# A decoder layer on eight cores: the last tile's experts in four banks, and a new order of all engines' work

### What does this kernel compute?

```python
x = x + attn(layernorm(x))           # qkv = x @ w_qkv + b_qkv, rotation of q and k by head, softmax, @ w_fc + b_fc
c = ctx * ctx                        # r_t = 0.9 * r_(t-1) + c_t along the sequence
x = x + layernorm(x) * r
h = layernorm(x)
sel = argmax(relu(h @ W1 + b1) @ W2 + b2)
x = x + sum over e of (sel == e) * (h @ expert_W[e] + expert_b[e])
```

### What was edited?

Tile 3's experts are computed in four products of 256 columns in four banks, in the order 2 and 3, 0 and 1, 6 and 7, 4 and 5. ScalarE masks experts 2, 3 and 6, GpSimd sums them (`sum_two`, `sum_three`), and VectorE picks 0, 1, 4 and 5, adds GpSimd's sum, and picks 7 into the output. `sum_late` is gone. On GpSimd, the clear of V comes behind two smaller ones, the clears of `shift_sb` and `eb_all` wait for the first normalisation, and the clears for the FFN's tiles come behind the expert biases. x's tiles 2 and 3 are loaded earlier. The products of zeros before the end are gone, and the others are 16, 3, 4, 2, 4, 2 in place of 16, 2, 3, 9, 2. The banks are given out anew and the work of each engine through attention is put in another order.

```diff
 BANKS = {
...
-    "y0": (2, 5, 1, 2),
-    "y1": (1, 7, 6, 3),
+    "y0": (5, 3, 2),
+    "y1": (2, 6, 7),
+    "z0": (4,),
+    "z1": (5,),
+    "z2": (1,),
+    "z3": (6,),
 }
...
             sp.dma_start(b_sb[0:1, :], row(b_qkv[0:2 * P])).then_inc(b_in, 16)
+            sp.dma_start(X[:, 2, :], x_t[2]).then_inc(x_in[2], 16)
+            sp.dma_start(X[:, 3, :], x_t[3]).then_inc(x_in[3], 16)
             sp.dma_start(lower_sb[:, :], lower).then_inc(lower_in, 16)
             sp.dma_start(b_cut[:, 0:CUT_QK], cut(b_qkv[0:2 * P], CUT_QK)).then_inc(cut_in, 16)
             sp.dma_start(b_cut[:, CUT_QK:], cut(b_fc, CUT - CUT_QK)).then_inc(cut_in, 16)
-            sp.dma_start(X[:, 2, :], x_t[2]).then_inc(x_in[2], 16)
-            sp.dma_start(X[:, 3, :], x_t[3]).then_inc(x_in[3], 16)
...
-            v_room(0)
             run_room(0)
             v_ones(0)
+            v_room(0)
             pool.wait_ge(S["mean1"], 1)
             root(1, 0)
+            pool.wait_ge(S["norm1"], 1)
             shift_room(0)
             eb_room(0)
             pool.wait_ge(S["mean1"], 2)
             root(1, 1)
+            pool.wait_ge(S["mean1"], 3)
+            root(1, 2)
             pool.wait_ge(lower_in, 16)
             pool.wait_ge(cut_in, 32)
             b_above0(0)
...
+            pool.wait_ge(S["scale_one3"], 1)
+            sum_two(3)
+            pool.wait_ge(S["late_sum"], 3)
             pool.wait_ge(S["pick3"], 3)
-            pool.wait_ge(S["late_sum"], 3)
             add3(2)
+            pool.wait_ge(S["sum_two"], 1)
+            pool.wait_ge(S["scale_one6"], 1)
+            sum_three(3)
```

VectorE's part at the start, before tile 3's division and at the end, then ScalarE's end, and TensorE's expert stage:

```diff
             mean(1, 1)
-            dve.wait_ge(S["root1"], 2)
-            norm1(1)
             dve.wait_ge(x_in[2], 16)
             stats(1, 2)
...
             mean(1, 3)
+            dve.wait_ge(S["root1"], 2)
+            norm1(1)
+            dve.wait_ge(S["root1"], 3)
+            norm1(2)
...
             stats(3, 0)
-            dve.wait_ge(S["project_out"], 3)
-            stats(2, 2)
             dve.wait_ge(S["weigh_low"], 4)
             invert(3)
...
             norm3(0)
+            dve.wait_ge(S["project_out"], 3)
+            stats(2, 2)
...
+            dve.wait_ge(S["two_experts0"], 1)
+            pick_one(0, 3, x2, run_a)
             dve.wait_ge(S["pick2"], 3)
             pick(3, 2)
+            dve.wait_ge(S["pick_one0"], 1)
+            pick_one(1, 3, run_a, run_a)
+            dve.wait_ge(S["pick_one1"], 1)
+            dve.wait_ge(S["two_experts2"], 1)
+            pick_one(4, 3, run_a, run_a)
+            dve.wait_ge(S["pick_one4"], 1)
+            pick_one(5, 3, run_a, run_a)
+            dve.wait_ge(S["sum_three"], 1)
+            dve.wait_ge(S["pick_one5"], 1)
+            add_scaled(3)
+            dve.wait_ge(S["add_scaled"], 1)
+            pick_one(7, 3, run_b, O)
...
-            scale_late(3, 1)
+            act.wait_ge(S["two_experts1"], 1)
+            scale_one(0, 2, 3)
+            scale_one(1, 3, 3)
+            act.wait_ge(S["two_experts3"], 1)
+            scale_one(2, 6, 3)
...
+            def two_experts(i, t):
+
+                z = bank(f"z{i}", 0)[:, 0:2 * P]
+                mm(z, ones_rows[:, :], eb_all[:, 2 * P * i:2 * P * i + 2 * P], start=True, stop=False)
+                mm(z, x3T[:, t, :], ew_sb[:, 2 * i:2 * i + 2, :].rearrange("p e n -> p (e n)"), start=False,
+                   stop=True).then_inc(S[f"two_experts{i}"], 1)
...
-            experts(0, 1)
+            hidden(1)
             pe.wait_ge(S["norm3"], 3)
             turn_x3(2)
-            hidden(1)
             experts(1, 1)
             pe.wait_ge(S["relu"], 2)
             logits(1)
+            pe.wait_ge(S["copy_x3T"], 3)
             hidden(2)
             pe.wait_ge(S["norm3"], 4)
             turn_x3(3)
-            experts(1, 2)
-            pe.wait_ge(S["copy_x3T"], 4)
-            hidden(3)
+            experts(0, 1)
             pe.wait_ge(S["relu"], 3)
             logits(2)
-            experts(0, 2)
+            hidden(3)
+            experts(1, 2)
             pe.wait_ge(S["relu"], 4)
             logits(3)
-            experts(0, 3)
-            experts(1, 3)
-            warm(banks[7], 9)
-            pe.wait_ge(S["scale_late"], 4)
-            sum_late(3)
+            experts(0, 2)
+            two_experts(1, 3)
+            two_experts(0, 3)
+            two_experts(3, 3)
+            pe.wait_ge(S["one_hot"], 3)
+            two_experts(2, 3)
```

More of the change, by code:

```diff
@@ L43 @@
 BANKS = {
[L44 to L52, removed]
-    "y0": (2, 5, 1, 2),
-    "y1": (1, 7, 6, 3),
+    "rs": (5,),
+    "xq": (0, 1, 3, 5),
+    "k": (2, 4, 0, 7),
+    "s0": (7, 1, 1, 5),
+    "s1": (2, 4, 0, 3),
+    "e0": (3, 6, 4, 4),
+    "e1": (6, 2, 7, 2),
+    "c": (1, 6, 0, 3),
+    "d": (7, 4, 1, 0),
+    "y0": (5, 3, 2),
[4 more added lines that the diff above has]
+    "z3": (6,),
 }
@@ L140, in decoder_layer @@
         O = sb("O", [P, tiles, P])
+        run_a = sb("run_a", [P, tiles, P])
+        run_b = sb("run_b", [P, tiles, P])
         x_in = [sem(f"x_in{t}") for t in range(tiles)]
@@ L146, in decoder_layer @@
         S = {n: sem("s_" + n) for n in (
[L147 to L155, removed]
+            "turn_x project_qv project_k turn_k turn_q scores_T1 scores1 turn_max1 subtract1 turn_max0 "
+            "scores_T0 subtract0 weigh_low turn_att project_out sum_decay turn_x3 hidden experts1 logits "
[3 rows of a table added]
+            "pick_one5 add_scaled pick_one7 copy_id copy_xT hi_v hi_q hi_k copy_qT square_ctx copy_mT1 high1 "
+            "copy_mT0 exp1 exp0 high0 copy_attT copy_rs copy_x3T relu scale_late scale_one2 scale_one3 "
+            "scale_one6 b_room b_sb_room preset run_room v_ones v_room root1 shift_room eb_room b_above0 "
+            "b_rest1 b_above1 b_lowest eb_above0 eb_rest1 eb_above1 eb_lowest ffn_room low1p root2 root3 "
+            "pair_sum late_sum add3 sum_two sum_three half0 half1 scores0 divide_a"
         ).split()}
@@ L197, in _ @@
             sp.wait_ge(S["b_lowest"], 1)
+            sp.dma_start(b_rows[0:BPARTS, 2 * P:], b_low[:, CUT_QK:]).then_inc(b_row_in, 16)
             sp.dma_start(b_rows[0:BPARTS, 0:2 * P], b_low[:, 0:CUT_QK]).then_inc(b_row_in, 16)
-            sp.dma_start(b_rows[0:BPARTS, 2 * P:], b_low[:, CUT_QK:]).then_inc(b_row_in, 16)
+            sp.wait_ge(S["lo_v"], 2)
+            move_v(0, 0, 0)
+            move_v(0, 0, 1)
+            sp.wait_ge(S["eb_lowest"], 1)
+            sp.dma_start(eb_all[0:BPARTS, :], eb_rows[:, :]).then_inc(eb_row_in, 16)
+            move_v(0, 1, 0)
             sp.wait_ge(S["ffn_room"], 1)
@@ L300, in pair_sum, with sum_two, sum_three @@
                 g.tensor_tensor(pairs[:, t, :, :], late[:, t, 0:2, :], late[:, t, 2:4, :], ALU.add).then_inc(S["pair_sum"], 1)
+            def sum_two(t):
+                g.tensor_tensor(pairs[:, t, 0, :], late[:, t, 0, :], late[:, t, 1, :], ALU.add).then_inc(S["sum_two"], 1)
+            def sum_three(t):
+                g.tensor_tensor(pairs[:, t, 1, :], pairs[:, t, 0, :], late[:, t, 2, :], ALU.add).then_inc(S["sum_three"], 1)
             def late_sum(t):
@@ L341, in _ @@
             eb_lowest(0)
-            pool.wait_ge(S["high1"], 1)
+            ffn_room(0)
+            pool.wait_ge(S["exp1"], 1)
             low(1, 0)
@@ L482, in pick, with pick_one, add_scaled @@
                                        op0=ALU.mult, op1=ALU.add).then_inc(S[f"pick{e}"], 1)
-            def add3_sum(t):
-                v.tensor_tensor(O[:, t, :], bank("d", t)[:, 0:P], mine[:, t, 0, :], ALU.add).then_inc(S["add3_sum"], 1)
+            def pick_one(e, t, before, to):
+                couple, i = divmod(e, 2)
+                y = bank(f"z{couple}", 0)[:, P * i:P * i + P]
+                v.scalar_tensor_tensor(out=to[:, t, :], in0=y, scalar=mask[:, t, e:e + 1], in1=before[:, t, :],
+                                       op0=ALU.mult, op1=ALU.add).then_inc(S[f"pick_one{e}"], 1)
+            def add_scaled(t):
+                v.tensor_tensor(run_b[:, t, :], run_a[:, t, :], pairs[:, t, 1, :], ALU.add).then_inc(S["add_scaled"], 1)
             still_room(0)
@@ L520, in _ @@
             copy_kT(0)
-            dve.wait_ge(S["hi_q"], 2)
+            dve.wait_ge(S["hi_v"], 2)
+            lo_q(1)
             lo_v(1)
-            lo_q(1)
             dve.wait_ge(S["hi_k"], 2)
             lo_k(1)
-            dve.wait_ge(S["scores0"], 1)
+            dve.wait_ge(S["scores1"], 1)
+            maximum(1, 0)
             maximum(0, 0)
@@ L535, in _ @@
             lo_q(2)
+            dve.wait_ge(S["hi_k"], 3)
+            lo_k(2)
             dve.wait_ge(S["scores0"], 2)
             maximum(0, 1)
+            dve.wait_ge(S["hi_q"], 4)
+            lo_q(3)
             dve.wait_ge(S["scores1"], 2)
             maximum(1, 1)
-            dve.wait_ge(S["hi_v"], 4)
-            lo_v(3)
-            lo_q(3)
             dve.wait_ge(S["turn_k"], 3)
             copy_kT(2)
+            lo_v(3)
```

(246 more changed lines are left out.)

70 lines of the change are left out of this document (11 added, 59 removed), and 3 rows, old and new, of the table S.

### What did one profiled run look like?

How to read it: one execution, slowest core, us unless ns; L and a number is a source line. 1 busy time by engine, 2 the same in 40 slices (tenths; PEclk the granted TensorE clock), 3 DMA queues, 4 the chain that set the end, 5 groups by cost and what they waited for, 6 DMA issues and landing times.

```text
span 48.1 us, 1477 instructions; the slowest of 8 cores (46.5 to 48.1 us)
## 1 busy us (share of the span) xinstructions
PE 43.7 (91%) x573; PEld 32.3 (67%) x573; DVE 34.8 (72%) x113; ACT 27.0 (56%) x75; POOL 22.2 (46%) x53
## 2 busy tenths in 40 slices
PE   1998799999999999999999999989999999999900
PEld 1763388987876886897989968939545576546600
DVE  1644436486998985935998599998999789798220
ACT  0670204429987789899999894033166359625100
POOL 5999087988000000638080040628548632897000
PEclk9999999999999999999999999999999999999999
DMA  0350413841033003229200000000000001001101
GB/s 0 96 170 28 116 32 72 150 122 33 2 61 70 7 2 75 60 57 298 82 14 0 7 0 14 7 0 0 0 0 0 0 0 54 0 0 54 54 7 54
DMA packets 5121, 2.17 MB, mean 45 GB/s; under 512 B 2009, under 2 KB 5114, under 8 KB 5114
## 3 DMA queue, kind: packets, MB, share of 16 engines
q1 hardware_dynamic: 4826, 1.81, 15.3%
q10 hardware_dynamic: 288, 0.26, 1.6%
HBM read 1.51 MB, written 0.26 MB: 37 GB/s over the span
## 4 chain that ended last, share of the span: by engine, by line
PE 71%; DVE 13%; DMA 5%; issue 3%; ACT 1%; POOL 1%; ACTq 1%; DVEq 0%
PE ps L997 14%; PE ps L903 6%; PE ps L940 6%; PE ps L924 6%; DMA X<-in_x_dram 5%; PE ps L914 4%; PE ps L950 4%; PE ps L996 4%; PE ps L946 3%; PE ps L895 3%; PE ps L959 3%; DVE att L450 2%; DVE st L401 2%; PE ps L884 2%; PE ps L982 2%
## 5 line engine op out<-in xcount | busy, mean ns | idle before, releaser
L293 POOL TENSOR_TENSOR rstd<-mv,half 128x1 f32<-128x1 f32 x12 | 6.6, 551 | 8.7 <-DVE mv L404 8.6
L884 PE MATMUL ps<-still 128*128 128x256 f16 x41 | 7.8, 348 | 1.1 <-DVE still L391 1.1
L997 PE MATMUL ps<-ew_sb,x3T 128*128 128x512 f32 x16 | 8.2, 592 | 0.0
L296 POOL TENSOR_TENSOR EL<-ET,EH 128x512 f16<-128x512 f32 x3 | 3.5, 1156 | 9.7 <-ACT EH L744 9.0
L884 PEld LDWEIGHTS ps<-still 128*128 128x128 f16 x41 | 5.0, 125 | 2.8 <-DVE still L391 1.1
L434 DVE TENSOR_REDUCE mx<-ps 128x8 f32<-128x512 f32 x8 | 5.3, 684 | 1.4 <-PE ps L924 1.4
L759 ACT ACTIVATE late<-ps,mask 128x128 f32<-128x128 f32 x15 | 4.3, 372 | 2.3 <-PE ps L997 1.4
L744 ACT ACTIVATE EH<-ps 128x512 f16<-128x512 f32 x8 | 4.8, 604 | 0.3 <-PE ps L950 0.3
L481 DVE SCALAR_TENSOR_TENSOR mine<-ps,mask,mine 128x128 f32<-128x128 f32 x13 | 4.5, 347 | 0.6 <-ACT late L759 0.4
L740 ACT ACTIVATE ET<-ps 128x512 f32<-128x512 f32 x8 | 4.7, 602 | 0.0
L438 DVE TENSOR_TENSOR EL<-ET,EH 128x512 f16<-128x512 f32 x5 | 3.4, 676 | 0.8 <-ACT ET L740 0.8
(11 more groups left out here) (104 smaller groups left out, 102.3 us busy)
## 6 DMA issues: line engine op xcount, KB each, us to landing
ew_sb<-in_L_ffn_expert_W_dram SPq DMA_DIRECT2D x1, 512.0 KB, 4.5
V<-Vn SPq DMA_DIRECT2D x8, 36.0 KB, 2.1
X<-in_x_dram SPq DMA_DIRECT2D x4, 64.0 KB, 3.2
C<-in_ctx_dram SPq DMA_DIRECT2D x1, 256.0 KB, 3.7
out_dram<-O SPq DMA_DIRECT2D x4, 64.0 KB, 1.6
w_sb<-in_L_attn_w_qkv_dram ACTq DMA_DIRECT2D x1, 192.0 KB, 4.6
late_sb<-in_late_dram SPq DMA_DIRECT2D x1, 68.0 KB, 3.4
ident<-in_early_dram ACTq DMA_DIRECT2D x1, 64.0 KB, 2.4
```

The source lines that it names most:

```text
L293: g.tensor_tensor(rstd[:, n - 1, t, :], mv[:, n - 1, t, 1:2], half[:, :], ALU.pow).then_inc(S[f"root{n}"], 1)
L884: mm(ps[:, 0:WARM_COLS], still[:, 0:P], still[:, :], start=True, stop=True)
L997: mm(y, x3T[:, t, :], ew_sb[:, es, :].rearrange("p e n -> p (e n)"), start=False, stop=True).then_inc(S[f"experts{half}"], 1)
```

### How long did it take before?

| | |
|---|---|
| median of 3 runs | 49.91 us (49.62 to 49.93) |
| the profiled execution | 49.94 us, its span on the slowest core 48.1 us |
| spans of the 8 cores | 46.5 to 48.1 us |
| PE busy | 43.7 us (91%), 573 products |
| DVE busy | 34.8 us (72%) |
| ACT busy | 27.0 us (56%) |
| POOL busy | 22.2 us (46%) |
| chain that ended last | PE 71%, DVE 13%, DMA 5%, issue 3% |
| PE busy, 8 to 26 us | 17.86 of 18.00 us |
| PE busy, 26 to 33 us | 6.76 of 7.00 us |
| PE busy, 33 to 43.8 us | 10.80 of 10.80 us |
| PE busy, 43.8 to 48.1 us | 1.90 of 4.30 us |

### Faster or slower?

Run time went down by 4.9%.

| | before | after |
|---|---|---|
| median | 49.92 us (49.62 to 50.11, 4 runs) | 47.47 us (47.24 to 47.67, 4 runs) |
| ratio | 1 | 0.951 (95% interval 0.945 to 0.958) |
| spans of the 8 cores in the profiled execution | 46.5 to 48.1 us | 44.8 to 45.9 us |
| first projection, slowest core | 6.04 us | 5.54 us |
| first expert product, slowest core | 33.58 us | 31.97 us |

What follows compares the result with a forecast made beforehand. TensorE was taken to bound the kernel from 8 us to the last expert product, with a short chain behind it. 49.9 - 0.8 (tail) - 0.2 (between attention and experts) = 48.9, leaned to 49.0 us, range 48.1 to 49.9.

Steps and rivals of the forecast that it cites:

- The bound: From 8 us to the last expert product TensorE is busy almost without a gap and bounds most of the change.
- The tail: Behind the last expert product: summing products go, three picks and one add remain; 2.3 us falls by about 0.8.
- The start: VectorE's first normalisation, 0.76 us beside GpSimd's clears: counted 0, as the next product waits for projection weights until 6.01.
- Between attention and experts: TensorE's 1.14 us of zero products while tile 3's division is late; one statistic moves behind it: 0.2 us less.
- the reordered middle: New order of work in the middle of the kernel: counted as nothing, since TensorE fills it either way.
- The way to the other side: Before 14 us bias rows and second normalisation delay TensorE, and GpSimd's sum is late: near 50.6 us; slower had chance 0.11.
- The sum: Whole kernel: 49.9 less 0.8 and 0.2 gives 48.9, leaned to 49.0 for some worse hand-overs.

Runs made afterwards that it cites:

- the late loads: Kernel after with x's tiles 2 and 3 loaded behind lower and b_cut, as in the kernel before: 48.62 us, ratio 0.972 to the kernel before.

### Why was the prediction right or wrong?

**The main cause.** The time fell by 2.45 us, from 49.92 to 47.47, and the largest part of it, 1.2 to 1.5 us, is an idle gap of TensorE at the very start that the change closed on most cores. In the kernel before, GpSimd's clears of two tiles run beside VectorE's first normalisation, which then takes 0.76 us in place of 0.34, and TensorE, through with its products of zeros at 4.66 us, idles 0.3 to 0.6 us before the first transpose. Behind that gap some cores stay at the 1.2 GHz level until 9 to 10 us and come to the first scores 0.8 to 1.5 us later than the others. In 20 executions of the kernel before that were measured for this study, 58 of 160 core spans were 47.6 us or more, none lay between 47.0 and 47.6, and no execution was free of a core of 47.6 us or more, a late one; the time is that of the slowest. With one wait added, so that the clears follow the normalisation, the kernel before took 48.41 us in place of 49.81; with the clears left as they were and two more products of zeros over the gap, 48.57; and with that wait alone taken from the kernel after, it took 48.97 in place of 47.47. The traces fit. In the profiled executions of the eight kernels, 22 of 64 cores idled 0.4 us or more before the first transpose. Six cores still had the long durations at the pair of products for k (0.59 to 0.64 us in place of 0.39), and all six are among the 22; none of the other 42 cores had them.

**The bound.** The prediction said that TensorE bounds the kernel from 8 us to the last expert product. Busy it was, but on the slowest core at the lower level until about 10 us, and a busy share does not show that. On a core that was not late the stretch from the first projection to the first expert product became 0.55 us shorter: 26.37 us on core 0 before, 25.82 on core 0 after.

**The tail, 0.8 us.** Right: 2.35 us became 1.61 in the traces, and GpSimd's sum of three was just in time, 0.36 us ahead of the add. The prediction had tied this to tile 2's masks moving forward, and rightly: the new tail alone in the kernel before, without that move, shortened the tail by 0.44 us, with VectorE waiting 0.40 us for GpSimd.

**The start, counted as 0.** This is the step that failed. The prediction saw VectorE's first normalisation take 0.76 us beside GpSimd's clears and set it aside, because the next product "waits for the projection weights until 6.01 anyway". It priced the wait by when that product starts, and not by how long the products behind it take. With two more products of zeros and nothing else changed, that product still started at 5.85 to 6.19 us, and the time fell by 1.24 us. And the row was of one core, the slowest, and named the last of several waits. On core 0 of the same trace the same product waits for ScalarE's copy of the transposed tile, at 5.82, and its weights took 2.9 us to land in place of 4.6. With the normalisation short, the first projection started at 5.54 on the slowest core of the kernel after. The row that mattered was one that it did not take up, TensorE's idle time of 0.49 us before the transpose: cheap as a wait, dear because of what the engine's level did behind it. The two durations of the same products, 0.85 us for three products of zeros on core 3 and 0.49 on core 0, were in the trace. The Trainium skill has in "SBUF — State Buffer", section "Who interferes with whom", that a `tensor_scalar` of VectorE can run in a mode that holds the ports it shares with GpSimd, and that one of the two then waits. The trace agrees in that the same normalisation took 0.76 us beside the clears and 0.34 to 0.35 without them; that the ports are the reason is not shown by these runs.

**Between attention and experts 0.2 us, and nothing for the reordered middle.** Somewhat small, by what is left. The kernel before with the wait and the new tail together took 47.89 to 48.25 us in its three executions without a late core; the kernel after took 47.47, some 0.7 us less. Of that, 0.3 us is the tail, with GpSimd's sum in time. The first expert product of the median core starts 0.4 us earlier than in the kernel with those two parts, at 31.3 in place of 31.7 us. That 0.4 is what is left for the new order, the earlier loads, the banks and the other products of zeros, and how much of it is the one statistic moved behind tile 3's division was not tried. Putting the loads of x's last two tiles back in the kernel after took 48.30 and 48.34 us in the two executions without a late core, 0.9 more, since VectorE's new order leans on them.

**The way to the other side.** The prediction's rival was that later bias rows and a later second normalisation hold TensorE up before 14 us and GpSimd's sum comes late, for 50.6 us, a time that it did not work out from rows. It did not come. The second normalisation, now behind four statistics, started at 6.36 us in place of 6.80, because the four tiles had landed, and the bias rows' moves were issued at 8.27 and 9.10 us in place of 8.44 and 9.26.

**The sum.** 0.8 for the tail was right (0.74), 0.2 for the rest of the order stands against 0.4 on the median core, and 0 for the start should have been 1.4, or 1.5 by the wait taken out again; together 2.5 to 2.6 against the measured 2.45. Reading one core of eight was the flaw behind it: the spans of 46.5 to 48.1 us stood in the table, and they fall in two groups in its trace, five cores at 46.5 to 46.8 and three at 47.7 to 48.1.

### What carries over to other kernels?

On several cores, look at the spans of all of them first: where they fall into two groups, compare one core of each line by line before any cost is put on a change, since the time is that of the late group. An idle gap of TensorE among its first products cost a late core here up to three times its own length (0.49 us idle on core 3, its first scores 1.2 to 1.5 us behind those of the cores that were not late); fill it with a product or two of zeros, or shorten what it waits for, and check by the durations of equal products, not by the granted clock. A clear that nobody waits for yet belongs behind the first work on the critical path, not beside it.

### What did the runs show of the hardware that was not expected?

- The same program with a gap of some 0.5 us went two ways on cores of one chip: the first projection took 0.67 us on five cores and 1.19 on three. With the gap filled, both durations still occur for that first pair (1.19 on cores 5 and 6 of the kernel with two more products of zeros), but all cores had reached the high level by the pair for k, at 7.0 to 7.7 us, with 0.39 us.
- The gap did harm only where the level had not yet risen. Of the 22 cores, over eight traces, that idled 0.4 us or more before the first transpose, 13 ran the transpose in 0.30 to 0.34 us, so the level had risen by then, and none of them was late; 9 ran it in 0.44 or 0.45 us, and six of these were late. In none of the 13 did the level fall again by the pair for k, which took 0.39 us.
- How often it does harm differs between programs: in the kernel after with the clears at once, only one of eight cores in each of four executions was late, though all had the normalisation of 0.76 us in the profiled one; in the kernel before it was 1 to 5 of eight. What in the two programs makes that difference was not tried.
- A late load of x can open the same gap. In the profiled execution of the late loads, core 3 got its first tile late, TensorE idled 0.76 us before the first transpose, and the pair for k took 0.59 us at 8.78; its span was 47.1 us, the longest of the eight. In the kernel after, core 5 had such a gap too, of 0.55 us, and was not late: its transpose took 0.30 us.
